# A generated 32-channel chain: upsampling and the convolution after it as one convolution of eight taps, with its weights made on the chip

## The edit

The upsampling and convolution 2 become one convolution of eight taps per output parity pair. Its weights depend on the sample: GpSimd scales the raw weights of convolution 2 by the style (`scaled_weights`), TensorE multiplies them with the raw upsampling weights (`products`: 80 small matmuls a phase, of 96 or 32 columns), ScalarE copies the products out of PSUM, and GpSimd makes three rounds of adding neighbours (`blurred`). `conv2` then reads `y0` itself: per half three rounds with 64 weight columns, two with 32, and two corrections at the ends that have one column each (`GHOSTS`). `up`, its two evacuations and the even and odd signals are gone; a short VectorE addition at both ends of `y2` is new. Products for phase `n + 1` are made in phase `n`, between blocks of the linear map, and both halves of `conv2` now come ahead of that map. Layer 3's adapter stacks its three matmuls along the contraction and becomes one. In the setup `b0`, the gate matrix and the addition of `w0` move to GpSimd and ScalarE, the table's bias terms get twelve matmuls, the three groups of setup products no longer wait for each other through PSUM banks, and `x` is first loaded there.

```diff
-UP = (
-    ((1, 0), (2, 1)), ((0, 1), (1, 1), (2, 0)), ((0, 0),),
-    ((2, 0),), ((0, 0), (1, 1), (2, 1)), ((0, 1), (1, 0)),
-)
-UP_FACTORS = (0.25, 0.75)
+RAW, TAPS_V, GHOSTS = 2 * TAPS - 1, 2 * TAPS + 2, 2
...
+PAIRS_V = ((3, 0), (1, 1), (5, -1))
+PAD = 2
...
+            for p in range(KB):
+                act.wait_ge(w0_done, p + 1)
+                a.activation(w0_add[:, p], ps[p][:], ACT.Copy).then_inc(w0_copied, 1)
...
+            g.tensor_tensor(mix[:], coeffs[:], scales[:], ALU.mult).then_inc(mix_done, 1)
+            pool.wait_ge(mix_done, 1)
+            for kk in range(2):
+                g.tensor_tensor(b0[:, kk], b0[:, kk], mix[:, kk:kk + 1].broadcast_to((P, LEN)),
+                                ALU.mult).then_inc(b0_ready, 1)
+            pool.wait_ge(loaded["gate"], 16)
+            pool.wait_ge(loaded["delta"], 16)
+            for kk in range(4):
+                g.tensor_tensor(gmat[:, kk], gate_t[:, kk].unsqueeze(2).broadcast_to((P, 8, R2)),
+                                delta[:].unsqueeze(1).broadcast_to((P, 8, R2)), ALU.mult).then_inc(gm_ready, 1)
+            pool.wait_ge(loaded["w0"], 16)
+            for p in range(KB):
+                pool.wait_ge(w0_copied, p + 1)
+                g.tensor_tensor(w0[:, p], w0_add[:, p], w0[:, p], ALU.add).then_inc(w0_ready, 1)
...
+            for i, (large, small_) in enumerate(((0, 1), (2, 1))):
+                v.scalar_tensor_tensor(out=keep["up"][:, :, TAPS + i], in0=cw[:, 1, :, large], scalar=-3.0,
+                                       in1=cw[:, 1, :, small_], op0=ALU.mult, op1=ALU.subtract)
...
+            pe.wait_ge(bias_q_ready, ROWS)
+            pe.wait_ge(bias_v_ready, 1)
+            for l in range(LAYERS):
+                for kind in range(3):
+                    at = (l % 2 * 3 + kind) * 2 * GROUPS * ROWS
+                    last = pe.matmul(ps[l // 2][:, at:at + 2 * GROUPS * ROWS], bias_q[:, l, kind],
+                                     bias_v[:, l].rearrange("p u f -> p (u f)"), start=True, stop=True)
+            last.then_inc(bias_done, 1)
+
             pe.wait_ge(b0_ready, 2)
             pe.wait_ge(loaded["a0"], 16)
             pe.wait_ge(var_ready, 1)
+            pe.wait_ge(bias_copied, 2)
...
-                pe.wait_ge(w0_ready, p + 1)
-                pe.matmul(ps[p][:], as2[:, p * P:(p + 1) * P], bs2[:], start=True, stop=True).then_inc(w2_done, 1)
-
-            pe.wait_ge(gm_ready, 1)
+                pe.matmul(w2_ps[p], as2[:, p * P:(p + 1) * P], bs2[:], start=True, stop=True).then_inc(w2_done, 1)
+
+            pe.wait_ge(gm_ready, 4)
             pe.wait_ge(loaded["a2"], 16)
             pe.wait_ge(loaded["b2"], 16)
-            pe.wait_ge(w2_ready, KB)
+            pe.wait_ge(w0_copied, KB)
...
+            def scaled_weights(n):
+
+                if n:
+                    pool.wait_ge(pr_done, n)
+                g_.tensor_tensor(w2s[:], keep["cw"][:, 2, layer(n)].rearrange("p t o -> p (t o)").unsqueeze(1)
+                                 .broadcast_to((P, ROWS, TAPS * CH)),
+                                 columns(n, T_A + 1).unsqueeze(2).broadcast_to((P, ROWS, TAPS * CH)),
+                                 ALU.mult).then_inc(w2s_ready, 1)
+
+            def blurred(n):
+
+                pool.wait_ge(raw_ready, tiles(n, ROWS))
+                chain_ = ((raw_v, sum_v[0], 1), (sum_v[0], sum_v[1], 1), (sum_v[1], wv, 0))
+                for i, (src, dst, at) in enumerate(chain_):
+                    if i:
+                        pool.wait_ge(v_sums, 2 * n + i)
+                    count = RAW + 1 + i
+                    ins = g_.tensor_tensor(dst[:, :, at:at + count].rearrange("p r k o -> p r (k o)"),
+                                           src[:, :, 0:count].rearrange("p r k o -> p r (k o)"),
+                                           src[:, :, 1:count + 1].rearrange("p r k o -> p r (k o)"), ALU.add)
+                    ins.then_inc(v_sums if i < 2 else wv_ready, 1)
+
+            pool.wait_ge(halos_zero, 1)
+            scaled_weights(0)
+            blurred(0)
...
+                if n + 1 < PHASES:
+                    scaled_weights(n + 1)
+                    blurred(n + 1)
...
-            def evacuate_up(n, banks, parity, done, ready):
-
-                end, inner = ((0, slice(1, LEN)), (LEN - 1, slice(0, LEN - 1)))[parity]
-                act.wait_ge(done, n + 1)
-                for r in ON_ACT:
-                    s = column(n, T_A + 1, r)
-                    a.activation(y1[parity][:, r, 1 + inner.start:1 + inner.stop], banks[r][:, inner], ACT.Identity,
-                                 bias=column(n, T_B + 1, r), scale=s)
-                    a.activation(y1[parity][:, r, 1 + end:2 + end], banks[r][:, end:end + 1], ACT.Identity,
-                                 bias=column(n, T_E, r), scale=s).then_inc(ready, 1)
+            def products(n):
+                act.wait_ge(pr_done, n + 1)
+                if n:
+                    act.wait_ge(wv_ready, n)
+                for r in range(ROWS):
+                    a.activation(raw_v[:, r, 1:RAW + 1].rearrange("p k o -> p (k o)"), bank_a[r][:, 0:RAW * CH],
+                                 ACT.Copy).then_inc(raw_ready, 1)
+                    a.activation(wv[:, r, TAPS_V:].rearrange("p k o -> p (k o)"),
+                                 bank_a[r][:, RAW * CH:(RAW + GHOSTS) * CH], ACT.Copy).then_inc(ghosts_ready, 1)
...
+                dve.wait_ge(y2_dve, tiles(n, 2 * u + 2))
+                dve.wait_ge(y2_act, tiles(n, 2 * u + 2))
+                ends = y2[u][:, :, 1:LEN + 1:LEN - 1]
+                at = ROWS * (n % 2)
+                v.tensor_tensor(ends, ends, keep["tab"][:, n // STEP, layer(n), T_E + 2 * u:T_E + 2 * u + 2, at:at + ROWS]
+                                .rearrange("p e r -> p r e"), ALU.add).then_inc(y2_ends, 1)
...
-            def up(n, parity):
-                if parity == 0:
+            def products(n):
+
+                pe.wait_ge(w2s_ready, n + 1)
+                if n:
+                    pe.wait_ge(y2_ends, 2 * n)
+                for s, at, first, count in (*((t, CH * t, 0, TAPS) for t in range(TAPS)),
+                                            (TAPS, RAW * CH, TAPS - 1, 1), (TAPS + 1, (RAW + 1) * CH, 0, 1)):
+                    for d in range(ROWS):
+                        for r in range(ROWS):
+                            rows, c = slice(CH * r, CH * (r + 1)), (r + d) % ROWS
+                            ins = pe.matmul(bank_a[r][CH * c:CH * (c + 1), at:at + count * CH],
+                                            keep["up"][rows, layer(n), s],
+                                            w2s[rows, (r + c) % ROWS, first * CH:(first + count) * CH],
+                                            start=(s == 0), stop=True, skip_group_check=True)
+                ins.then_inc(pr_done, 1)
+
+            def conv2(n, u):
+
+                if u == 0:
                     pe.wait_ge(y0_act, evacuated(n))
                     pe.wait_ge(y0_dve, evacuated(n))
+                    pe.wait_ge(wv_ready, n + 1)
+                    pe.wait_ge(ghosts_ready, tiles(n, ROWS))
                 elif n:
                     pe.wait_ge(y3t_ready, tiles(n - 1, KB))
-                unit((bank_b, bank_a)[parity], layer(n), [(keep["up"], 3 * parity + t, y0, t - 1) for t in range(TAPS)],
-                     (upe_done, upo_done)[parity])
-
-            def conv2(n, u):
-
-                for ready in (y1e_act, y1e_dve, y1o_act, y1o_dve):
-                    pe.wait_ge(ready, evacuated(n, u + 1))
-                if u:
-                    pe.wait_ge(y2_act, tiles(n, 2))
-                    pe.wait_ge(y2_dve, tiles(n, 2))
-                else:
-                    pe.wait_ge(y1o_act, evacuated(n))
-                    pe.wait_ge(y1o_dve, evacuated(n))
-                even, odd = y1
-
-                for i, (src, shift, tap, count, col) in enumerate((
-                        (even, 0, 1, 2, 0), (odd, 0, 0, 2, 0), (odd, -1, 2, 1, 0), (even, 1, 0, 1, CH))):
+                banks = (bank_b, bank_a)[u]
+                steps = [(tap, 2, 0, PAD + shift, LEN, 0) for tap, shift in PAIRS_V]
+
+                steps[1:1] = [(TAPS_V, 1, 0, PAD, 1, 0), (TAPS_V + 1, 1, 1, PAD + LEN - 1, 1, LEN - 1)]
+                steps += [(0, 1, 1, PAD + 2, LEN, 0), (TAPS_V - 1, 1, 0, PAD - 2, LEN, 0)]
+                for i, (tap, count, parity, start, length, at) in enumerate(steps):
                     for d in range(2):
                         for r in range(ROWS):
                             rows, h = slice(CH * r, CH * (r + 1)), (r + d) % 2
-                            at = 2 * CH * h + col
-                            ins = pe.matmul(bank_a[r][at:at + CH * count],
-                                            keep["cw"][rows, 2, layer(n), tap:tap + count].rearrange("p t o -> p (t o)"),
-                                            src[rows, 2 * u + h, 1 + shift:1 + shift + LEN],
```

(151 more changed lines are left out.)

161 lines of the change are left out of this document (77 added, 84 removed).

## The program it belongs to

```python
TYPES = ('same', 'upsample', 'same', 'downsample')   # CIN = COUT = 32, K = 3

def _layer(x, style, w, b, mw, mb, typ):
    s = style @ mw.T + mb
    weight = SCALE * w * s[:, None, :, None]
    demod = lax.rsqrt(jnp.sum(weight * weight, axis=(2, 3)) + EPS)
    weight = weight * demod[:, :, None, None]
    if typ == 'same':
        out = jax.vmap(_conv_same)(x, weight) + b[None, :, None]
    elif typ == 'upsample':
        out = jax.vmap(_conv_up)(x, weight.transpose(0, 2, 1, 3)) + b[None, :, None]
        out = _blur(out, 2.0 * blur_k, (1, 1))
    elif typ == 'downsample':
        xb = _blur(x, blur_k, (2, 2))
        out = jax.vmap(_conv_down)(xb, weight) + b[None, :, None]
...
x = x + _L0_ffn_ref(_L0_cond_ref(x, ...), ...)    # and so for layers 1, 2 and 3
```

## Where the time went without the edit

| what | value |
|---|---|
| median of three runs | 1373.24 us (1373.08 to 1375.06) |
| profiled execution | 1371.32 us, span 1369.5 us |
| PE busy | 1304.5 us (95% of the span) |
| DVE, ACT, POOL busy | 598.1, 432.6, 308.2 us |
| chain that ended last | PE 92% |
| granted TensorE clock, mean | 0.994 |
| PE idle ahead of `conv0`, in all (L892, from `xs`) | 13.1 us |
| POOL `xs<-x,tab`, 512 elements a partition | 1041 ns each |
| adapter matmuls of the linear map (L1030) | 192, each starts 0.23 us after the one before |
| setup: PE waits for `b` before L385 | 18.6 us, until 47.0 us |
| setup: last PE work ends, first instruction of the loop | 75.3 us, 80.6 us |

### Its profile

How to read it: one execution, slowest core, us unless ns; L and a number is a source line. 1 busy time by engine, 2 the same in 40 slices (tenths; PEclk the granted TensorE clock), 3 DMA queues, 4 the chain that set the end, 5 groups by cost and what they waited for, 6 DMA issues and landing times.

```text
span 1369.5 us, 41939 instructions
## 1 busy us (share of the span) xinstructions
PE 1304.5 (95%) x19392; PEld 736.4 (54%) x19392; DVE 598.1 (44%) x1152; ACT 432.6 (32%) x751; POOL 308.2 (23%) x274
## 2 busy tenths in 40 slices
PE   4658999999999999999999999999999999999997
PEld 4224555655555556555555555565556555555565
DVE  3614443444443444444433444444434444435442
ACT  2014433333432323334322333323323333313331
POOL 0033322132321220322221121422211122422100
PEclk9989999999999999999999999999999999999999
DMA  6153200001313000002111200002110200001001
GB/s 242 61 177 125 94 3 1 1 2 56 155 63 113 14 2 2 2 3 86 63 63 46 80 2 2 2 1 87 64 49 30 79 2 2 2 1 63 3 17 46
DMA packets 20861, 65.48 MB, mean 48 GB/s; under 512 B 4016, under 2 KB 4528, under 8 KB 16208
## 3 DMA queue, kind: packets, MB, share of 16 engines
q1 hardware_dynamic: 19104, 61.04, 12.4%
q10 hardware_dynamic: 1584, 1.76, 0.4%
HBM read 43.92 MB, written 18.87 MB: 46 GB/s over the span
## 4 chain that ended last, share of the span: by engine, by line
PE 92%; DVE 1%; issue 0%; POOL 0%; DMA 0%; ACT 0%
PE bank_b L1019 27%; PE bank_b L892 16%; PE bank_a L933 14%; PE bank_a L949 12%; PE bank_a L892 8%; PE bank_b L977 5%; PE bank_a L959 4%; PE bank_b L1030 3%; PE bank_b L1000 1%; PE bank_b L1012 1%; PE bank_b L990 1%; PE bank_b L1002 0%; POOL xs L604 0%; DMA x_in<-in_x 0%; DVE y3t_lo L767 0%
## 5 line engine op out<-in xcount | busy, mean ns | idle before, releaser
L604 POOL TENSOR_TENSOR xs<-x,tab 128x512 f32<-128x512 f32 x96 | 99.2, 1041 | 693.9 <-DVE x L781 693.9
L1019 PE MATMUL bank_b<-w_hi,y3t_hi 128*128 128x512 f32 x512 | 209.8, 410 | 0.0
L1019 PE MATMUL bank_b<-w_lo,y3t_hi 128*128 128x512 f32 x512 | 202.1, 395 | 0.6 <-issue 0.6
L1019 PE MATMUL bank_b<-w_hi,y3t_lo 128*128 128x512 f32 x512 | 202.3, 395 | 0.0
L744 DVE TENSOR_SCALAR y<-bank_a,tab 128x512 f32<-128x512 f32 x128 | 97.8, 806 | 239.1 <-PE bank_a L933 239.1
L632 ACT ACTIVATE y<-bank_a,tab 128x512 f32<-128x512 f32 x128 | 92.7, 775 | 296.6 <-PE bank_a L933 296.6
L949 PE MATMUL bank_a<-y,w_down 64*32 64x512 f32 x3072 | 172.2, 591 | 1.2 <-DVE y L744 1.2
L933 PE MATMUL bank_a<-y_even,cw 32*64 32x512 f32 (+1 forms) x2048 | 144.5, 606 | 4.1 <-ACT y_odd L648 2.2
L638 ACT ACTIVATE y<-bank_a,cb,tab 128x512 f32<-128x512 f32 x64 | 49.7, 776 | 274.3 <-PE bank_a L949 274.3
L933 PE MATMUL bank_a<-y_odd,cw 32*64 32x512 f32 (+1 forms) x2048 | 133.1, 593 | 0.0
L892 PE MATMUL bank_a<-y,w_up 32*32 32x512 f32 x3072 | 126.6, 597 | 3.3 <-issue 3.3
(11 more groups left out here) (149 smaller groups left out, 1515.5 us busy)
## 6 DMA issues: line engine op xcount, KB each, us to landing
w_hi<-w_scratch SPq DMA_DIRECT2D x9, 1024.0 KB, 6.2
w_lo<-w_scratch SPq DMA_DIRECT2D x9, 1024.0 KB, 8.5
x_in<-in_x SPq DMA_DIRECT2D x32, 256.0 KB, 4.3
out_x<-out_tile SPq DMA_DIRECT2D x32, 256.0 KB, 2.4
w_raw<-w_scratch SPq DMA_DIRECT2D x3, 1024.0 KB, 10.1
w_scratch<-w_hi SPq DMA_DIRECT2D x3, 1024.0 KB, 4.1
w_scratch<-w_lo SPq DMA_DIRECT2D x3, 1024.0 KB, 7.9
w<-in_w SPq DMA_DIRECT2D x2, 1024.0 KB, 13.6
```

Source lines behind the costliest of these rows:

```text
L604: nc.gpsimd.tensor_tensor(xs[:, b, 1:LEN + 1], src[:, b], column(n, T_S, b).broadcast_to((P, LEN)), ALU.mult).then_inc(xs_ready, 1)
L1019: ins = pe.matmul(lin_ps[b][:], y3t[yi][:, k, P * b:P * (b + 1)], w[use(m) % 2][wi][:, k], start=(k == 0 and i == 0), stop=(k == KB - 1 an ...
```

## Timing with the edit

Faster: a run takes 5.1% less time than it did.

The changed kernel takes 1304.15 us (median of four runs, 1301.32 to 1306.01) against 1373.16 us before (median of four as well): 0.949 of the time, interval 0.947 to 0.951, 69 us less. Its profiled execution took 1306.01 us with a span of 1304.2 us, 65.3 us under the span before.

The account below looks back on a forecast made before the run. TensorE was taken to bound the loop, 95% busy and 92% of the chain that ended last. 1373 - 80 (convolution) - 15 (adapter) + 20 (loop waits) + 15 (pipeline filling) - 12 (setup wait) = 1301 us, between 1265 and 1375 us.

Parts of the forecast that it names:

- The price of the tiny matmuls: Products in each phase on TensorE: 80 product matmuls estimated at 1.8 us, with 16 tiles working side by side.
- its rival: Tiny matmuls cost 28 ns an instruction as in setup: 224 take 6.3 us a phase, about 1426 us; slower had chance 0.12.
- The 64 one-column corrections: End corrections of the new convolution, 32 matmuls a phase: estimated at 0.6 us a phase.
- The price of a dense stretch: TensorE's tiny instructions: issue is cheap, since thirty-two weight loads start within 0.23 us.
- The adapter: Layer 3's adapter loses 64 of 192 matmuls at 0.23 us each, another 15 us less.
- waits in the loop: Allowance of 20 us given back in the loop, where serial weight making and expert selection have little cover.
- filling the pipeline: Allowance of 15 us given back at the start of the kernel.
- GpSimd's weights for the next phase: Serial weight making, 6.5 us of 13 us on GpSimd, must fit where TensorE has only 12 to 14 us of work.
- the expert selection: In layer 1, selecting experts also has less cover; no size of its own.
- the 72 us forecast: Whole kernel: from 1373 us down to 1301 us, with chance 0.86 for faster by over 0.2%.
- the convolution's gain: Upsampling and convolution 2 in the loop: 12.6 us removed, 10.1 us added, 2.5 us less a phase, 80 us over 32 phases.

## Looking back

### Why the prediction was right

**The main cause.** TensorE is the limit, before and after (92% and 87% of the chain that ended last), and the change takes work off its queue: it is busy for 1233.0 us in place of 1304.5 us. In a phase, 6.5 us of upsampling and twice 3.0 us of convolution 2 (12.6 us) became 8.75 us of one convolution and 1.78 us of products. This shows as 2.2 us less in an undisturbed phase, 68 us over the 31 phases between the first and the last `down` (the adapter's share left out). Predicted, from rounds of matmuls in the trace before, were 2.5 us a phase and 80 us. With the convolution alone kept, the adapter as before and of the setup's changes only the bias matmuls, the kernel took 1342.74 us against 1374.2 us for the kernel before in the same series: 31 us of gain net, after all that it gives back.

**The price of the tiny matmuls.** The prediction took 1.8 us for the 160 small product instructions and pointed to 32 weight loads that start in 0.23 us; its rival took 28 ns each from the setup. Measured: 1.78 us, 11 ns each. That the size was hit so closely is in part luck, as 32 in 0.23 us are 7 ns each and would give 1.15 us; what it had right is that such instructions follow each other far faster than in the setup. The 28 ns of the setup belong to four tiles side by side and 64 columns; the products use sixteen tiles and 96 or 32 columns, and no run separates the two. The Trainium skill, "TensorE: Matmul & The Clock Gate", section "Back-to-back issue gap", gives about 60 cycles, a floor of about 25 ns, for 1 to 64 columns in an isolated matmul. The Trainium skill, same page, section "Measured speedup vs the span model", gives about 4 ns of issue for each further tile of packed matmuls. The trace's 11 ns lies between the two, and is what counts here. The 64 one-column corrections were put at 0.6 us a phase; leaving them out saved 1.0 us a phase, so this term was too small by 13 us in all.

**The price of a dense stretch.** The prediction treated issue as cheap without limit. It is not: with the products run twice the kernel took 1481.18 us, 177 us more where the second set itself accounts for 57 us. TensorE stood still 45 times in its products, 83.8 us in all, in 19 of its 32 doubled sets once and in 13 twice, and then always with 128 matmuls and 128 weight loads between the two stalls. With 16 harmless matmuls put into an idle stretch of the setup, the same work took 1322.82 us in place of 1304.15 us and had 11 such stalls in the products in place of 2 (14.5 us for 2.7 us); 2.0 us of the 19 us lie ahead of the first `down`. Every one of the 124 such stalls in nine traces, before, after and in the experiments, ended 2.2 to 2.9 us after a packet of the instruction queue began. So TensorE had used up its instructions and waited for the next packet.

The page after shows 168 packets and 2.75 MB there, 16.4 KB each. The Trainium skill, "Runtime: NRT & Kernel Launch", section "Instruction fetch mechanics", has blocks of 16 KiB or 256 instructions, and the trace agrees; it also calls the cost of crossing a block's border mostly hidden. With eight such stalls for 168 packets the trace of the changed kernel agrees in the main. It does not where instructions are used fastest, as in the products, with 160 matmuls and as many weight loads within 1.8 us; there the measurement decides. The 512-column work is not free of it: of the eight stalls two stand in the products, three in the linear map, where TensorE resumes about 2 us behind the end of the products, and three in the new convolution, and in the kernel before three of four stood in the upsampling. The changed kernel stands well in this respect, with 7.4 us of such stalls; the 1304 us hold for this alignment of its code.

**The adapter.** Predicted 15 us for 64 fewer matmuls at 0.23 us. Undoing the stacking lengthened an undisturbed phase of layer 3 by 1.8 us, 14.7 us over its eight phases. The whole grew by 29 us: the code shifted, and 9.6 us more of instruction stalls came with it; the last 4 to 5 us stay open. The term was right, and the difference of two totals would have mismeasured it.

**What came back.** The prediction allowed 20 us for waits in the loop and 15 us for filling the pipeline. The loop's loss was 12.1 us, but not where it was looked for: GpSimd's weights for the next phase delayed the first convolution once after the start, by 3.5 us, and the expert selection never. TensorE instead waited eight times 1.5 us for VectorE to add the effective weights, since half of convolution 2 no longer stood between the two. This step of the prediction failed in its cause, and an allowance made for something else, 8 us too large, covered it. Moving the two matmuls of the effective weights ahead of the products, and the addition one step ahead, removed the waits and gave 1290.19 us, 14 us less than the changed kernel.

At the start the chain of making the first weights shows in full: the setup's last matmul ends 13 us earlier (62.3 for 75.3 us), but the first convolution starts only 4.4 us earlier (84.0 for 88.4 us). The next ten phases lose 15 us more than before against their undisturbed lengths. Part of that is the clock. The windows of the changed kernel (stretch, its length, busy time of PE, PEld, DVE, ACT and POOL, then granted clock, DMA share and GB/s):

```profile
69.00:84.00 15.00, 2.54 (x166) 2.27 (x169) 0.00 (x0) 1.36 (x8) 10.84 (x9) 0.50 0.39 120
84.00:106.00 22.00, 16.65 (x488) 7.25 (x496) 4.93 (x8) 6.09 (x16) 6.01 (x6) 0.81 0.15 50
106.00:122.00 16.00, 12.46 (x204) 4.87 (x189) 2.83 (x4) 4.44 (x8) 15.84 (x12) 0.81 0.03 11
```

TensorE is busy for 2.5 of 15 us while POOL makes the first weights, and the granted clock is 0.50, the lower of its two levels (1.2 GHz); it is still 0.81 in the mean of the next two stretches, where the kernel before had 1.00 from 95 us on. In the stretch from 106 us a `down` group takes 6.8 us that takes 5.4 us later. The 15 us can be estimated in parts, though no run separates them. The wait of the first convolution is 3.5 us, and "issue" stalls take 7.4 us where the kernel before had 3.3 us. From 106 to 180 us the granted clock is 0.94 in the mean, which is 9 us at the lower level and at most 5 us lost. Together that is some 12 of the 15 us.

**The sum.** 81 us of shorter phases (13 us of it the adapter), less 12 us for `w_sum` and 15 us in the first phases, give the 53 us of the loop; with 8 us ahead of the first `down` and 4 us at the end that is 65 us between the two traces. That the 72 us forecast came so close is partly luck, as its terms missed in both directions: the convolution's gain was 12 us too high, mostly for the end corrections, and the allowance for waits in the loop was 8 us too large.

### What to carry to other kernels

Price a change on the limiting engine by rounds: sixteen 32 x 32 tiles side by side made 160 tiny instructions cost 1.78 us, so weights made on the chip for each sample can pay for whole rounds of 512 columns. Keep dense runs of tiny matmuls short; mixing them with long ones may help too, but no run here tried it. When two variants differ by one or two per cent, look at the stalls without a releaser before crediting the edit: the place of the code alone moved this kernel by 19 us. When a block of work is moved, ask which short wait it used to cover; here that was 12 us, given back by moving two matmuls.

### What was not expected of the hardware

- TensorE can use up its instructions: with the products run twice, at about 11 ns for a weight load and a matmul, it stopped for 1.0 to 2.9 us at a time, 45 times in 32 phases, and when twice in one set, then 256 instructions apart. All 124 stalls of this kind in the nine traces ended 1.2 to 1.6 us after a packet of 16 KB of the instruction queue had ended.
- Sixteen extra matmuls of eight columns in an idle stretch of the setup made the whole kernel 1.4% slower, 32 only 0.4%.
- Matmuls of a single column are not free beside 512-column ones on the same tiles: 64 instructions cost 1.0 us a phase.
